# Three of four quantised weight tiles computed in transposed layout, with scales broadcast through DRAM and delta added by DMAs

### What is the reference?

```python
# x (64, 32, 512); weight (512, 512); lora_A (64, 512); lora_B (512, 64); codebook of 64 levels
lora_delta = lora_B @ lora_A * 0.5
cb = codebook / max(|codebook|)
scale = exp(scale_log)                       # one scale for each row and each group of 128 columns
wg = (weight + lora_delta).reshape(512, 4, 128)
normalized = wg / scale
quantized = cb[searchsorted((cb[:-1] + cb[1:]) * 0.5, normalized)]
w = (quantized - normalized) + normalized
w_eff = (w * scale).reshape(512, 512) + lora_delta
x = x + x @ w_eff.T
W = expert_weights[token]                    # (64, 32, 32), one 32x32 matrix for each batch
x = x + einsum('bct,bcd->bdt', x, W)
```

### What was edited?

Tiles 1 to 3 are now held with the 128 input columns of a group on the partitions and the 512 (group, feature) pairs along the row, which is the layout the products take. The host lays these weights out so; the delta matmuls produce it so, with four matmuls of 128 columns for a tile in place of one of 512. Tile 0 stays as it was, turn included. In the new layout a scale varies along the row, so scales and their inverses are turned by TensorE once, copied by ScalarE, written to DRAM, and read back broadcast to all partitions (`spread`). All of that, and the adds of delta to `w_sb` and (twice) to `fixed` for tiles 1 to 3, go through GpSimd's DMA queue. VectorE no longer adds delta or makes `fixed` for tiles 2 and 3; its `eff` is two multiplications and two additions of 256 columns in place of four fused ones of 128. `m_hi` is rounded from `eff` in SBUF in two halves, and the products of a new tile wait for each half.

```diff
-        scale = sb("scale", [P, OC, G])
-        rscale = sb("rscale", [P, OC, G])
+        scales = sb("scales", [P, 2, OC, G])
+        scale, rscale = scales[:, 0], scales[:, 1]
+        rows_sb = sb("rows_sb", [2 * NSC, P])
+        spread = sb("spread", [P, 2, OC - 1, T])
 
         delta = sb("delta", [P, OC, T])
-        wg = sb("wg", [P, OC, T])
-        norm = sb("norm", [P, OC, T])
+        wg = sb("wg", [P, T])
...
+            for u in range(1, OC):
+                sp.dma_start(fixed[:, u], weight[u * P:(u + 1) * P]).then_inc(w_again[u], 16)
...
-            pool.dma_start(w_sb[:, ADDED], delta[:, ADDED], accum_op=ALU.add).then_inc(delta_on_wg, 16)
+            def add_to_wg(u):
+                pool.wait_ge(delta_ready, u + 1)
+                pool.wait_ge(w_in[u], 16)
+                pool.dma_start(w_sb[:, u], delta[:, u], accum_op=ALU.add).then_inc(delta_on_wg[u], 16)
+
+            def add_to_fixed(u, before):
+                pool.wait_ge(w_again[u], 16)
+                if before:
+                    pool.wait_ge(delta_on_fixed[u], before)
+                pool.dma_start(fixed[:, u], delta[:, u], accum_op=ALU.add).then_inc(delta_on_fixed[u], 16)
+
+            def spread_rows(table, first, done):
+                rows = scale_rows[table * OC * G + first * G:(table + 1) * OC * G].rearrange("(o s) n -> o (s n)", o=1)
+                pool.dma_start(spread[:, table, first - 1:].rearrange("p u n -> p (u n)"),
+                               rows.broadcast_to([P, (OC - first) * T])).then_inc(done, 16)
+
+            add_to_wg(1)
 
             pool.wait_ge(levels_counted, 1)
             used_levels = pool.value_load(count_i[0:1, 0:1], min_val=1, max_val=L)
             with pool.If(used_levels <= SLOTS + 1):
                 for u in range(OC):
                     pool.sem_inc(fixed_ready, 1)
-            pool.wait_ge(w_again, 16)
-            pool.dma_start(fixed[:, ADDED], delta[:, ADDED], accum_op=ALU.add).then_inc(delta_on_fixed, 16)
-            pool.wait_ge(delta_on_fixed, 16)
-            pool.dma_start(fixed[:, ADDED], delta[:, ADDED], accum_op=ALU.add).then_inc(delta_on_fixed, 16)
+            pool.wait_ge(rows_kept, 1)
+            pool.dma_start(scale_rows, rows_sb[:]).then_inc(rows_out, 16)
+            pool.wait_ge(rows_out, 16)
+            inverse_1 = scale_rows[OC * G + G:OC * G + 2 * G].rearrange("(o s) n -> o (s n)", o=1)
+            pool.dma_start(spread[:, 1, 0], inverse_1.broadcast_to([P, T])).then_inc(first_inverse_spread, 16)
+            spread_rows(0, 1, scales_spread)
+            add_to_fixed(1, 0)
+            add_to_fixed(1, 16)
+            spread_rows(1, 2, inverses_spread)
+            for u in range(2, OC):
+                add_to_wg(u)
+                add_to_fixed(u, 0)
+            for u in range(2, OC):
+                add_to_fixed(u, 16)
+            pool.wait_ge(scales_spread, 16)
...
             def high_m(u):
-                act.wait_ge(turned, u + 1)
-                nc.scalar.activation(m_hi[:, u].rearrange("p (g o) -> p g o", g=G), turn_bank, ACT.Copy
-                                     ).then_inc(m_hi_ready, 1)
+                if u == 0:
+                    act.wait_ge(turned, 1)
+                    nc.scalar.activation(m_hi[:, 0].rearrange("p (g o) -> p g o", g=G), turn_bank, ACT.Copy
+                                         ).then_inc(m_hi_ready, 2)
+                    return
+                for half in range(2):
+                    act.wait_ge(eff_ready, G + 2 * (u - 1) + half + 1)
+                    nc.scalar.activation(m_hi[:, u, HALVES[half]], eff[:, u % 2, HALVES[half]], ACT.Copy
+                                         ).then_inc(m_hi_ready, 1)
 
             def copy_out(n):
                 act.wait_ge(out_ready, n + 1)
...
+            act.wait_ge(rows_turned, 1)
+            nc.scalar.activation(rows_sb[:], ps[0:2 * NSC, TURN_BANK, 0:P], ACT.Copy).then_inc(rows_kept, 1)
...
-                nc.tensor.matmul(ps[:, LORA_BANKS[u]], lbt_sb[:, u * P:(u + 1) * P], la_sb, start=True, stop=True
-                                 ).then_inc(lora_ready, 1)
+                lbt_u = lbt_sb[:, u * P:(u + 1) * P]
+                if u == 0:
+                    last = nc.tensor.matmul(ps[:, LORA_BANKS[u]], lbt_u, la_sb, start=True, stop=True)
+                else:
+                    for g in range(G):
+                        group = slice(g * P, (g + 1) * P)
+                        last = nc.tensor.matmul(ps[:, LORA_BANKS[u], group], la_sb[:, group], lbt_u,
+                                                start=(g == 0), stop=(g == G - 1), skip_group_check=True)
+                last.then_inc(lora_ready, 1)
...
-            def turn(u):
-                if u == 0:
-                    pe.wait_ge(delta_ready, 1)
-                else:
-                    pe.wait_ge(m_lo_ready, u)
+            def turn_rows():
+                pe.wait_ge(delta_ready, 1)
+                pe.wait_ge(scaled, 1)
+                nc.tensor.transpose(ps[0:2 * NSC, TURN_BANK, 0:P], scales[:].rearrange("p t u g -> p (t u g)"), ident[:]
+                                    ).then_inc(rows_turned, 1)
+
+            def turn_first():
+                pe.wait_ge(delta_ready, 1)
+                pe.wait_ge(rows_kept, 1)
                 for g in range(G):
-                    pe.wait_ge(eff_ready, u * G + g + 1)
-                    last = nc.tensor.transpose(turn_bank[:, g, :], eff[:, u % 2, g * P:(g + 1) * P], ident[:])
+                    pe.wait_ge(eff_ready, g + 1)
+                    last = nc.tensor.transpose(turn_bank[:, g, :], eff[:, 0, g * P:(g + 1) * P], ident[:])
                 last.then_inc(turned, 1)
 
-            def add_pass(dst, mm, zz, u, n_cols, first=False, last=False):
+            def add_pass(dst, mm, zz, u, n_cols, first=False, last=False, halves_wait=False):
                 for g in range(G):
+                    if halves_wait and g % 2 == 0:
+                        pe.wait_ge(m_hi_ready, 2 * u + g // 2 + 1)
                     made = nc.tensor.matmul(dst, mm[:, u, g * P:(g + 1) * P], zz[:, g, n_cols],
...
-                if b == NB - 1 and u + 1 < OC:
-                    turn(u + 1)
...
+                if p == 1:
+                    turn_rows()
                 if p >= 1 and p - 1 not in DVE_LOW:
                     less_high(p - 1)
-            make_z(PAIRS - 1, between=lambda: turn(0))
+            make_z(PAIRS - 1, between=turn_first)
...
             def normalize(u):
-                if u == ADDED:
-                    dve.wait_ge(delta_on_wg, 16)
-                else:
-                    dve.wait_ge(wg_ready[u], 1)
-                dve.wait_ge(scaled, 1)
-                sum_u = w_sb[:, u] if u == ADDED else wg[:, u]
-                V.tensor_tensor(norm[:, u].rearrange("p (g i) -> p g i", g=G),
-                                sum_u.rearrange("p (g i) -> p g i", g=G), of_groups(rscale[:, u]), ALU.mult
-                                ).then_inc(normed[u], 1)
+                if u == 0:
+                    dve.wait_ge(wg_ready, 1)
+                    dve.wait_ge(scaled, 1)
+                    V.tensor_tensor(wg[:].rearrange("p (g i) -> p g i", g=G),
+                                    wg[:].rearrange("p (g i) -> p g i", g=G), of_groups(rscale[:, 0]), ALU.mult
+                                    ).then_inc(normed[0], 1)
+                    return
+                dve.wait_ge(delta_on_wg[u], 16)
+                dve.wait_ge(first_inverse_spread if u == 1 else inverses_spread, 16)
+                V.tensor_tensor(norm_of(u), w_sb[:, u], spread[:, 1, u - 1], ALU.mult).then_inc(normed[u], 1)
...
             def add_identity(u):
                 own = fixed[:, u, u * P:(u + 1) * P]
-                if u == ADDED:
-                    dve.wait_ge(delta_on_fixed, 32)
+                if u == 0:
+                    need(made[0])
                 else:
-                    need(made[u])
+                    dve.wait_ge(delta_on_fixed[u], 32)
                 V.tensor_tensor(own, own, ident[:], ALU.add).then_inc(fixed_made, 1)
 
             def low_m(u):
-                dve.wait_ge(m_hi_ready, u + 1)
+                dve.wait_ge(m_hi_ready, 2 * u + 2)
+                if u > 0:
+                    V.tensor_tensor(m_lo[:, u], eff[:, u % 2], m_hi[:, u].bitcast(F32), ALU.subtract
+                                    ).then_inc(m_lo_ready, 1)
...
             def make_eff(u, a):
                 dve.wait_ge(fixed_made, u + 1)
                 dve.wait_ge(fixed_ready, u + 1)
-                if u >= 2:
-                    dve.wait_ge(turned, u - 1)
+                if u == 0:
+                    need(a)
+                    for g in range(G):
+                        group = slice(g * P, (g + 1) * P)
+                        V.scalar_tensor_tensor(eff[:, 0, group], acc[:, group], scale[:, 0, g:g + 1],
+                                               fixed[:, 0, group], ALU.mult, ALU.add).then_inc(eff_ready, 1)
```

(132 more changed lines are left out.)

### What does the profiler show before the change?

The page is one execution under the profiler, slowest core; times in us unless marked ns, Lnnn a source line. Parts: engine busy times, 40 slices in busy tenths (PEclk is TensorE's granted clock), DMA queues, the critical chain, the costliest instruction groups (busy, mean ns, idle before and its releaser), DMA issues.

```text
span 75.4 us, 1119 instructions
## 1 busy us (share of the span) xinstructions
PE 71.5 (95%) x378; PEld 59.2 (78%) x378; DVE 54.3 (72%) x152; ACT 46.0 (61%) x69; POOL 4.7 (6%) x12
## 2 busy tenths in 40 slices
PE   4999999999999999999999999999999999999950
PEld 4933489998999988888878888878888878888940
DVE  4779999999948999999999989999999230000000
ACT  1998955899699999860267980368970360330520
POOL 4500004000003120000000000000000000000000
PEclk9999999999999999999999999999999999999999
DMA  1799999999933443023313033213033214033142
GB/s 17 187 292 360 398 363 212 343 330 325 404 115 66 73 87 57 27 112 139 109 39 143 0 139 139 91 48 139 0 139 139 77 62 148 21 118 139 64 145 70
DMA packets 7190, 11.08 MB, mean 147 GB/s; under 512 B 1808, under 2 KB 2096, under 8 KB 7184
## 3 DMA queue, kind: packets, MB, share of 16 engines
q1 hardware_dynamic: 6560, 10.16, 39.0%
q0 software_dynamic: 432, 0.79, 5.9%
q10 hardware_dynamic: 192, 0.06, 0.3%
HBM read 5.89 MB, written 4.19 MB: 134 GB/s over the span
## 4 chain that ended last, share of the span: by engine, by line
PE 89%; ACT 6%; issue 0%; DVE 0%
PE ps L486 58%; PE ps L463 15%; PE ps L444 6%; PE ps L439 3%; ACT z_hi L364 3%; PE ps L528 2%; ACT z_lo L368 2%; PE ps L481 2%; PE ps L470 2%; ACT raised L374 1%; ACT x_sb L432 1%; DVE one_w L559 0%
## 5 line engine op out<-in xcount | busy, mean ns | idle before, releaser
L392 ACT ACTIVATE x_sb<-ps 128x512 f32<-128x512 f32 x15 | 8.9, 596 | 14.5 <-PE ps L486 14.5
L486 PE MATMUL ps<-z_hi,m_lo 128*128 128x512 f32 (+1 forms) x68 | 17.6, 381 | 0.0
L486 PE MATMUL ps<-z_lo,m_hi 128*128 128x512 f32 (+1 forms) x68 | 17.5, 379 | 0.0
L486 PE MATMUL ps<-z_hi,m_hi 128*128 128x512 f32 (+1 forms) x68 | 17.3, 377 | 0.0
L463 PEld LDWEIGHTS ps<-blocks,x_sb 128*128 128x128 f32 x128 | 15.4, 192 | 1.3 <-issue 0.8
L463 PE MATMUL ps<-blocks,x_sb 128*128 128x128 f32 x128 | 15.6, 275 | 0.2 <-ACT z_lo L368 0.2
L486 PEld LDWEIGHTS ps<-z_lo,m_hi 128*128 128x128 f32 x68 | 12.1, 188 | 2.8 <-ACT m_hi L387 0.6
L486 PEld LDWEIGHTS ps<-z_hi,m_hi 128*128 128x128 f32 x68 | 12.4, 188 | 2.4
L486 PEld LDWEIGHTS ps<-z_hi,m_lo 128*128 128x128 f32 x68 | 12.1, 188 | 2.1
L703 DVE SCALAR_TENSOR_TENSOR kept<-norm,top,raised 128x512 f32<-128x512 f32 x18 | 12.7, 748 | 0.8 <-ACT raised L382 0.7
L382 ACT ACTIVATE raised<-kept,top_step 128x512 f32<-128x512 f32 x18 | 12.2, 722 | 1.0 <-DVE kept L703 1.0
(11 more groups left out here) (88 smaller groups left out, 62.5 us busy)
## 6 DMA issues: line engine op xcount, KB each, us to landing
x_sb<-in_x SPq DMA_DIRECT2D x8, 512.0 KB, 7.2
out<-x_sb SPq DMA_DIRECT2D x15, 256.0 KB, 2.4
w_sb<-in_weight SPq DMA_DIRECT2D x4, 256.0 KB, 5.8
fixed<-delta POOLq DMA_DIRECT2D x2, 256.0 KB, 3.3
lora_sb<-in_lora SPq DMA_DIRECT2D x1, 256.0 KB, 3.7
w_sb<-delta POOLq DMA_DIRECT2D x1, 256.0 KB, 7.7
fixed<-in_weight SPq DMA_DIRECT2D x1, 256.0 KB, 9.3
out<-x_sb SPq DMA_DIRECT2D x2, 128.0 KB, 1.9
```

The costliest lines, as they stand in the source:

```text
L392: nc.scalar.activation(out_sb[:, n], out_bank(n), ACT.Copy).then_inc(out_copied, 1)
L486: made = nc.tensor.matmul(dst, mm[:, u, g * P:(g + 1) * P], zz[:, g, n_cols], start=first and g == 0, stop=last and g == G - 1)
```

### How fast was the old version?

| | |
|---|---|
| time, median of 3 runs (lowest to highest) | 76.46 us (76.26 to 77.09) |
| the profiled execution: time, span | 77.27 us, 75.4 us |
| busy: TensorE matmul, VectorE, ScalarE, GpSimd | 95%, 72%, 61%, 6% |
| share of the chain that ended last on L486 (products) | 58% |
| one weight load of the delta matmuls near 8.5 us, with the idle time before it | 0.19 + 0.24 us (two loads for each 512-column fp32 matmul) |
| `scaled` (L638) done; first z in 9.76; turn of tile 0 on PE | 10.08; 9.76; 25.91 us |
| GpSimd waits: L319 for the second weight copy, then L321 for its own first add | 10.2 us; 2.7 us |
| DMA busy share | 9 tenths or more from about 3.8 to 20.7 us, 4 tenths or less from 22.6 us |

### What was expected?

TensorE was taken to bound the kernel where the change acts; 76.46 us less 1.5 for three turns plus 0.55 of added work gave 75.5 us if no weight tile came late. The forecast was 75.7 us, range 75.0 to 78.0.

### What happened to the run time?

New time over old: 1.030, so slower.

| | before | after |
|---|---|---|
| time, median (lowest to highest) | 76.6 us (76.26 to 77.09) | 78.95 us (78.56 to 79.17) |
| ratio, 95% interval | | 1.030 (1.022 to 1.037) |
| span of the profiled execution | 75.4 us | 77.2 us |
| first product of tile 0 starts | 27.27 us | 27.10 us |
| from tile 0 to tile 1 on TensorE | 11.45 us | 14.31 us |

The change made the kernel 3% slower. The last four rows of the table are differences of start times in the timeline of TensorE (41.41, 52.42 and 63.30 us after; 38.72, 50.10 and 61.48 before). Together they give +1.8 us, the difference of the spans: -0.2 at the start, +2.9 in tile 0, -0.4 and -0.5 in tiles 1 and 2. The medians differ by more, 2.35 us: the profiled execution before, at 77.27 us, was slower than the four that the median rests on, and what makes executions differ by that much stays open.

What follows compares the result with a forecast made beforehand.

Steps and rivals of the forecast that it cites:

- Three turns gone: TensorE's products: removing three turns, each costing 0.50 us with the wait for m_hi, saves 1.5 us, all on the path.
- the case that no tile comes late: Whole kernel: 76.46 - 1.5 + 0.55 = 75.5 us if no weight tile comes late.
- Extra work ahead of the products: TensorE before the products: narrower delta matmuls and turning the scales add 0.55 us in the sum.
- the turn of the scales: TensorE ahead of the products: turning the scales adds about 0.2 us.
- the narrower delta matmuls: TensorE ahead of the products: 128-column weight passes add some 0.3 to 0.4 us for three tiles.
- When the DMAs land: Tile 1's DMAs: write landed at 20.5 us, first inverse 24.5, scales 26.5, adds to fixed 28.3 and 31.6.
- How much lateness is free: Tile 1's adds, wanted by VectorE at 30.3 us: 1 us of delay costs nothing, anything beyond is paid in full.
- The strongest way to the other side: Tile 1: write and broadcasts wait behind loads, adds land near 34.5, TensorE stands 2.5 us, 78.0 us; slower by over 1%: 0.25.

### Why was the prediction wrong?

The forecast was 75.7 us with a range of 75.0 to 78.0, faster rather than slower; the measured time is 78.95 us, against 76.6 before. The main cause: delta is added twice to the second weight copy of tile 1 by two accumulating DMAs, one after the other, in GpSimd's queue behind 1 MB of broadcasts; the second lands at 34.2 us, and the products of tile 1 start 3.3 us later than they could. With these two adds alone made by one 0.68 us operation of VectorE the kernel took 76.22 us, and 2.3 of the 3.3 us were gone. The three turns that the change takes away give back 1.5 us, which is less.

- **Three turns gone, 1.5 us.** Right. TensorE's products of a tile with a turn in them took 11.38 to 11.45 us before and 10.88 after, where nothing made TensorE wait: 0.5 us a turn. With all late DMAs out of the way (adds of tile 1 by VectorE, broadcasts that wait for no DRAM write) the kernel took 75.45 us, against the 75.5 us predicted for the case that no tile comes late. That it came so close is in part luck, as the next term could not be seen at this size.
- **Extra work ahead of the products, 0.55 us.** Seen in part. From the first z matmul to the first product 17.51 us went by before and 17.73 after, and 17.72 to 17.75 in every other profiled kernel with the change in it: 0.22 us more, 0.12 of it at the turn of the scales, for which the prediction had 0.2. The rest, for the narrower delta matmuls, can't be told: they took 2.84 us for three tiles, but the z stage behind them began at 9.37 us instead of 9.76, and with the same matmuls ahead of it its start varied from 8.60 to 9.83 us over the profiled executions. The products began 0.17 us earlier, not 0.55 later.
- **When the DMAs land.** The step that failed: the prediction had the second add of delta to tile 1's copy landed at 31.6 us, only 1.3 us after VectorE wants it, and it landed at 34.2. The order was right and the schedule too early from its start: the write at 20.5 us (it was 21.6), the first inverse at 24.5 (26.9), the scales at 26.5 (29.0), the first add at 28.3 (30.2), the second at 31.6 (34.2). Of the 2.5 us by which the scales were late, 1.1 lie in the write and 1.3 in the broadcast of the first inverse, which landed 5.3 us after the write instead of 4.0. The broadcast of the scales took 6.5 us for 768 KB, and in the stretch from 24 to 28.6 us the DMA engines were 94% busy at 234 GB/s, where earlier loads ran at up to 400. The first add, issued at 23.3, landed 1.2 us after the scales. The second, issued 0.55 us after that, took 3.4 us, about as predicted.
- **How much lateness is free.** The prediction gave 1 us of slack and full price beyond. That held nearly: the identity step, which waits for the adds, started 3.9 us later than before (34.2 against 30.3), tile 1's products 3.3 us later than they could, so 0.6 us was free. With the adds at 34.2 this rule gives 75.5 + 2.9 = 78.4 us. What decides is the last wait alone. VectorE also stood 1.6 us for the late inverse, but by the same rule it would otherwise have stood that much longer for the adds: in the kernel whose broadcasts read x in place of the scales the inverse was in time, and VectorE stood 5.3 us for the adds and started the identity step at 35.0. Likewise TensorE's shorter waits, for the low part of z and for tile 0's own low part, only share out the same 3.3 us.
- **Which DMA is the cause.** With the broadcasts reading x instead of the written scales, and so issued 5 us earlier, the kernel was no better than the change (ratio to before 1.021, 1.013 to 1.030): the copy of the weights then came later and the two adds still ended at 35 us. With the adds of tile 1 by VectorE and that edit on top the median went from 76.22 to 75.45, and the start of tile 1 came 1.05 us sooner. So the DRAM trip costs about 1 us, but only once the adds no longer end later. Loading the copies of tiles 2 and 3 later left the time at 78.68 us.
- **Not an accident of order.** With both adds of tile 1 issued ahead of the scales they landed by 30.2 us and TensorE had no wait ahead of tile 1: it is the place behind the scales that makes them late. But TensorE then waited 2.66 us ahead of tile 2, and the kernel took 78.28 us in the profiled execution and 79.5 to 80.2 in three others. The adds of tile 2 let VectorE go on at 45.2 us where they did at 45.5 with the change; they had been as late there, but hidden, since TensorE was already behind. The queue carries 3.95 MB where it carried 0.79, and adds to the same tile wait for one another. That taking away four of its six adds to `fixed` cut the loss ahead of tile 2 from 2.8 to 0.9 us was seen in one profile; the times of that kernel, 75.54 to 78.60 us, scattered too much to decide anything.
- **The strongest way to the other side** named this very path, with the adds at 34.5 us, and they came at 34.2. Its price, 2.5 us and a time of 78.0, doesn't follow from the prediction's own slack: 34.5 is 4.2 us after 30.3, less 1 us that is 3.2 us, and 78.7 us, beyond the stated range. The measured time is 78.95 us. Its reason was right in part: it had the write and the broadcasts behind the loads of x and of the copies, but with the copies of tiles 2 and 3 loaded later the write landed only 0.7 us sooner; the larger part was the adds' place behind the broadcasts.

The Trainium skill, "DMA: Bandwidth & Descriptors", section "Issuing engines are not separate DMA queues", says that DMAs of all issuing engines run on the same 16 DMA engines and interleave. The trace agrees: broadcasts issued at 16.4 us on GpSimd's queue came with the landing of a weight copy from SyncE's queue at about 26.5 us instead of 23.0. The same page, section "Anatomy of one DMA — SWDGE (gpsimd) path", gives 2.0 us plus bytes at 436 GB/s for one DMA; by an estimate from that page a 256 KB add is 2.6 us. Here it took 3.3 to 3.4 us with the queue empty and 6.9 behind the broadcasts, and the measurement decides.

### What carries over to other kernels?

Work moved from a busy engine to a DMA queue is not free: write down for each tile when the last of its chained DMAs lands, and price each by a row of the same kind (a broadcast by a broadcast) and with what stands ahead of it in its queue. A chain of two DMAs that wait for one another costs two full latencies, here 3.3 to 3.4 us each with nothing ahead of them, where one 0.68 us operation on an engine with slack does the same. When a reordering of a queue frees one tile, look at when the DMAs of the next tile land before believing in it: its lateness may be there already, hidden by the first. And check a rival's price with the same rule as the forecast.

### What did the hardware show beyond that?

In the profiled execution of the kernel whose broadcasts read x (79.89 us), TensorE stood for 2.85 us ahead of the last product of tile 0; after it had started again, its granted clock fell from full speed to 0.50, the 1.2 GHz level. Timeline of TensorE, then the stretches with the granted clock as the column after the busy time:

```profile
37.97 1.37 PE L549 MATMUL ps<-z_lo,m_hi 128*128 128x512 f32 x4 [2.85 <-DVE z_lo L756]
39.14 1.91 PE L549 MATMUL ps<-z_hi,m_hi 128*128 128x512 f32 x4
40.85 1.71 PE L549 MATMUL ps<-z_hi,m_lo 128*128 128x512 f32 x4
```
```profile
39.00:42.00 3.00, 3.00 (x8) 0.50 1.10 266
42.00:44.00 2.00, 2.00 (x9) 0.96 0.90 202
```

From 37.97 to 42.39 three passes took 4.42 us where they take 2.72 at full speed, so the wait cost 1.7 us more than its length. The four executions of this kernel fit that: two with a mean granted clock of 0.978 took 79.69 and 79.89 us, two at the full clock 77.98 and 78.65. How long TensorE waited in those that weren't profiled is not known. With waits of 1.13 and 1.25 us in the change, and of 2.66 us with the adds first, the clock stayed full in the profiled executions. The Trainium skill, "TensorE: Matmul & The Clock Gate", section "What's actually happening", says that the clock is gated by how busy TensorE has been and has these two levels; the rows agree.
